# A graph layer: keys and gram of the attention move to the opening stage, duplicates are found in the merge

**Profile.** The page is one execution under the profiler, slowest core; times in us unless marked ns, Lnnn a source line. Parts: engine busy times, 40 slices in busy tenths (PEclk is TensorE's granted clock), DMA queues, the critical chain, the costliest instruction groups (busy, mean ns, idle before and its releaser), DMA issues. The chain is left out here.

```text
span 2552.8 us, 43663 instructions
## 1 busy us (share of the span) xinstructions
PE 2016.0 (79%) x10455; PEld 1649.5 (65%) x10455; DVE 1760.8 (69%) x5033; ACT 1476.2 (58%) x2519; POOL 1455.7 (57%) x983
## 2 busy tenths in 40 slices
PE   0048888899998888988978788877879367699978
PEld 0037777777776676776757575756667256488868
DVE  7338777788766666776767575766666266899845
ACT  1126666667776766777776757575757132366513
POOL 3118877778766666776656565756566454055500
PEclk9979999999999999999999999999999688699969
DMA  8798888888776777887768776868676963000012
GB/s 309 294 369 159 159 151 154 155 158 158 144 144 127 135 145 132 148 145 142 144 135 144 139 137 129 159 121 160 120 151 107 238 192 125 0 0 0 1 35 85
DMA packets 330428, 360.53 MB, mean 141 GB/s; under 512 B 35298, under 2 KB 294306, under 8 KB 330169
## 3 DMA queue, kind: packets, MB, share of 16 engines
q0 software_dynamic: 112896, 102.81, 33.1%
q1 hardware_dynamic: 206952, 225.15, 30.1%
q10 hardware_dynamic: 10384, 30.62, 3.1%
HBM read 196.98 MB, written 161.47 MB: 140 GB/s over the span
## 5 line engine op out<-in xcount | busy, mean ns | idle before, releaser
L637 POOL DMA_INDIRECT sums<-summed,out_idx x784 | 1237.2, 1578 | 665.5 <-ACT summed L883 373.8
L693 PE MATMUL bank<-wf,hidT 128*128 128x256 f32 x3136 | 822.1, 392 | 0.0
L693 PEld LDWEIGHTS bank<-wf,hidT 128*128 128x128 f32 x3136 | 560.6, 197 | 57.7
L875 ACT ACTIVATE hidT<-bank,bf 128x512 f32<-128x512 f32 x392 | 269.3, 687 | 387.1 <-PE bank L671 386.1
L1046 DVE TENSOR_TENSOR msg<-bank,gathered 128x512 f32<-128x512 f32 x392 | 270.6, 690 | 314.0 <-PE bank L693 255.2
L681 PE MATMUL bank<-window,spread 128*128 128x256 f32 x784 | 226.2, 371 | 259.0 <-DVE spread L1005 201.5
L1011 DVE TENSOR_TENSOR msg_low<-msg,msg_high 128x512 fp32r<-128x512 f32 x392 | 271.0, 691 | 139.6 <-ACT msg_high L895 133.2
L681 PEld LDWEIGHTS bank<-window,spread 128*128 128x128 f32 x784 | 132.2, 195 | 357.6 <-issue 179.4
L895 ACT ACTIVATE msg_high<-msg 128x512 fp32r<-128x512 f32 x392 | 245.9, 627 | 135.2 <-DVE msg L1046 134.1
L691 PE MATMUL bank<-gnn_bf_halves,ones 128*128 128x256 f32 x784 | 303.9, 388 | 0.0
L902 ACT ACTIVATE gathered<-bank 128x512 f32<-128x512 f32 x392 | 232.6, 593 | 92.6 <-issue 50.8
(11 more groups left out here) (266 smaller groups left out, 3198.9 us busy)
## 6 DMA issues: line engine op xcount, KB each, us to landing
window<-xn_halves SPq DMA_DIRECT2D x392, 128.0 KB
sums<-gate ACTq DMA_DIRECT2D x32, 800.0 KB, 19.9
src_row<-id_rows SPq DMA_DIRECT2D x98, 256.0 KB, 4.1
dst_row<-id_rows SPq DMA_DIRECT2D x196, 128.0 KB
attr<-attr_T SPq DMA_DIRECT2D x588, 40.0 KB
xn_stage<-xn_rows SPq DMA_DIRECT2D x21, 896.0 KB, 7.9
sums<-summed,out_idx POOLq DMA_INDIRECT x784, 5.2
res<-sums SPq DMA_DIRECT2D x14, 896.0 KB, 9.6
```

The lines of the kernel that those rows point to most:

```text
L637: nc.gpsimd.indirect_dma_start(g.sums_dram[k], bass.IndirectOffsetOnAxis(ap=out_idx[:, ET * c + t:ET * c + t + 1], axis=0), summed[c % 2][ ...
L693: mm = T.matmul(out, hidT[:, j // 2, f, ds((2 * (j % 2) + t) * P, P)], g.wf2[:, f, :], start=False, stop=f == CB - 1)
L875: A.activation(hidT[:, h, f, :], hps[:], ACT.Silu, bias=g.bf1[:, f:f + 1]).then_inc(hid_ready, 1)
```

**Starting point.**

| what | value |
|---|---|
| time, median of 3 (lowest to highest) | 2557.84 us (2551.3 to 2559.78) |
| profiled execution, its span | 2554.57 us, 2552.8 us |
| PE, DVE, ACT, POOL busy, share of the span | 79%, 69%, 58%, 57% |
| scatters (L637) in 160 to 200, 200 to 640, 1300 to 1700 us | 10, 216, 157 |
| idle of POOL before L637, 200 to 640 and 1300 to 1700 us | 97.3 us, 163.2 us |
| PE busy in 0 to 90, 700 to 1200, 2150 to 2552 us | 0, 435.80, 349.17 us |

**Computes.**

```python
xn = _layernorm(x)                                  # x: 6250 x 256
# messages over 100,000 edges, dst sorted, src random
filt = silu(rbf @ Wf1 + bf1) @ Wf2 + bf2            # rbf: 100000 x 20
agg = segment_sum(xn[dst] * filt, src)
# linear attention, 8 heads of 32
k = softmax(K, axis=nodes); context = k^T v         # K, Q, V = xn @ Wqkv
hgate = gelu((_layernorm(xn) * ln_g + ln_b) @ Wg1 + bg1)
mix = (Q context) * sigmoid(hgate @ Wg2 + bg2) @ Wproj + bproj
x = x + xn + batchnorm(mlp(agg)) + mix
x = x + slice_attention(_layernorm(x))
```

**Patch.** The opening stage now works group by group: it normalises in place, writes only the split halves, transposes the rows, makes K, keeps a running maximum, makes exponentials and a gram matrix of the group, and adds it to the sum, which is first scaled by the exponential of the maximum's change. It ends with the context and the query matrix. The loop's attention part makes only gate, query and output, spread over all chunks (56 places a group), and takes the second normalisation's scale from x. The gate is 1 + tanh(z/2), and the factor 0.5 is in the head mask. Two columns are added to the message: their merged sum tells, of powers of two by edge place, whether an edge is the first copy. Five chunks instead of one use two tables only; the other two tables are cleared inside the loop. In the diff, the three loops over groups are the opening's on TensorE, ScalarE and VectorE, in this order.

```diff
-FIRST_CHUNKS = 1
+FIRST_CHUNKS = 5
+FIRST_EXP = 127 + HALF_RANGE
+X_PARTS = (0, 1, 3, 5)
-PASS_CHUNKS = (4, 4, 6)
+PLACES = 4 * 14
+AT_HIDDEN = (6, 8)
+AT_SUM = (12, 13, 14, 15)
+AT_GATE = (24, 28, 32, 36)
+AT_QUERY = (26, 30, 34, 38)
+AT_PROJ = (42, 45, 48, 51)
...
+            for k in range(NG):
+                turn_x(k)
...
+                if k:
+                    turn_e(k - 1)
+                k_product(k)
...
+                else:
+                    gram_group(k - 1)
+            turn_e(NG - 1)
+            gram_group(NG - 1)
...
+            for k in range(NG):
+                if k:
+                    expo(k - 1)
+                copy_xT(k)
+                high_half(k)
+                if k + 2 < NG:
+                    root(k + 2)
...
+            for k in range(NG):
+                if k >= 2:
+                    add_group(k - 2)
+                if k + 2 < NG:
+                    row_stats(k + 2)
+                if k + 1 < NG:
+                    normalise(k + 1)
+                if k:
+                    copy_e(k - 1)
+                maxima(k)
...
+                V.tensor_reduce(neg_group[:], group_max[:], X, ALU.max, negate=True).then_inc(max_step, 1)
+                V.tensor_tensor(new[:], old[:], neg_group[:], ALU.min).then_inc(max_step, 1)
+                V.tensor_tensor(fade_log[:], new[:], old[:], ALU.subtract).then_inc(maxed, 1)
...
+                    op = V.scalar_tensor_tensor(out=gram_acc[:, f, :], in0=gram_acc[:, f, :], scalar=fade[k % 2][:, f:f + 1],
+                                                in1=gps[:, ds(f * C, C)], op0=ALU.mult, op1=ALU.add)
...
             def equal(i, p, j):
-                V.tensor_scalar(same[:, p, t, :], row, col, None, ALU.is_equal)
-                op = V.scalar_tensor_tensor(out=rank_scr[:, t, :], in0=row, scalar=col, in1=g.earlier[:],
-                                            op0=ALU.is_equal, op1=ALU.mult, accum_out=rank[:, t:t + 1])
+                V.tensor_tensor(same[:, p, 2 * j:2 * j + 2, :], src_row[:, p, ds(j * PC, PC)].rearrange("p (t n) -> p t n", n=P),
+                                g.src_f[:, ds(c * ET + 2 * j, 2)].unsqueeze(2).to_broadcast([P, 2, P]),
+                                ALU.is_equal).then_inc(same_ready, 1)
+            def out_rows(c, p, j):
+                dve.wait_ge(sum_ready, PAIRS * c + j + 1)
+                here = ds(c * ET + 2 * j, 2)
+                V.scalar_tensor_tensor(out=redirect[:, j % 2, :], in0=summed[p][:, ds(2 * j, 2), C], scalar=g.first_limit[:, 0:1],
+                                       in1=g.to_trash[:, here], op0=ALU.is_gt, op1=ALU.mult).then_inc(redirected, 1)
+                dve.wait_ge(redirected, PAIRS * c + j + 1)
+                V.tensor_tensor(out_idx[:, here], redirect[:, j % 2, :], g.src_f[:, here], ALU.add).then_inc(out_ready, 1)
...
             def scatter(c, j):
-                if j == 0:
-                    pool.wait_ge(out_ready, c + 1)
+                pool.wait_ge(out_ready, PAIRS * c + j + 1)
...
-                        mm = T.matmul(sps[:, ds(t * C, C)], same[:, p, 2 * j + t, :], half[:, j % 2, t, :],
+                        mm = T.matmul(sps[:, t, 0:XW], same[:, p, 2 * j + t, :], half[:, j % 2, t, :],
...
-                    A.activation(gate[:, f, ds(h * HC, HC)], bankK[:, 0:HC], ACT.Sigmoid,
-                                 bias=g.bg2[:, f:f + 1]).then_inc(k_free, 1)
+                    A.activation(gate[:, f, ds(h * HC, HC)], bankK[:, 0:HC], ACT.Tanh, scale=0.5,
+                                 bias=g.bg2h[:, f:f + 1]).then_inc(k_free, 1)
```

More of the change, by code:

```diff
@@ new lines, in opening, with rows_in, tokens_in @@
+def opening(nc, sem, sb, g):
+    x = sb("x_rows_a", [P, NT, C], F32)
+    halves = [sb(f"xn_halves{k}", [P, GT, 2, C], F32R) for k in range(2)]
+    e_node = sb("e_node", [P, GT, C], F32)
+    e_col = sb("e_col", [P, CB, GC], F32)
+    gram_acc = sb("gram_acc", [P, CB, C], F32)
+    gram = sb("gram", [P, CB, C], F32)
+    ctx_m = sb("ctx_m", [P, CB, P], F32)
+    head_mask = sb("head_mask", [P, P], F32)
+    var = sb("x_var", [P, NT], F32)
+    var2 = sb("xn_var", [P, NT], F32)
+    r2_rows = sb("r2_by_tile", [NT, P], F32)
+    group_max = sb("group_max", [P, CB, 2], F32)
+    neg_group = sb("neg_group", [P, CB], F32)
+    neg_max = [sb(f"neg_k_max{k}", [P, CB], F32) for k in range(2)]
+    fade_log = sb("fade_log", [P, CB], F32)
+    fade = [sb(f"fade{k}", [P, CB], F32) for k in range(2)]
+    k_part = [sb(f"k_part{k}", [P, CB, 2], F32) for k in range(2)]
+    k_both = sb("k_both", [P, CB], F32)
+    k_tot = sb("k_tot", [P, CB], F32)
+    k_inv = sb("k_inv", [P, CB], F32)
+    earlier = sb("earlier", [P, P], F32)
+    half_f = sb("half_f", [P, 1], F32)
+    trash_i = sb("trash_i", [P, 1], I32)
+    trash_f = sb("trash_f", [P, 1], F32)
+    ones_f = sb("ones_f", [BIAS_ROWS, P], F32)
+    wf1_raw = sb("wf1_raw", [SPAN, C], F32)
+    extremes = sb("extremes", [NCH, 2, PAIRS], F32)
+    ends_all = sb("ends_all", [P, 2, NW], F32)
+    widest = sb("widest", [1, 1], F32)
+    wide_f = lambda a: a[:].rearrange("p a b -> p (a b)")
+    ids = [wide_f(t)[0:NCH, 0:EC].bitcast(I32) for t in (e_node, e_col)]
+    ids16 = [wide_f(t)[0:NCH, EC:EC + EC // 2].bitcast(I16) for t in (e_node, e_col)]
+    late = halves[1][:].rearrange("p t k c -> p (t k c)").bitcast(F32)
+    src_i = late[:, 0:NCH * ET].bitcast(I32)
+    dst_w = late[:, NCH * ET:2 * NCH * ET]
+    x_in = [sem(f"x_in{k}") for k in range(len(X_PARTS))]
+    cols_in, cols_ready = sem("a_cols_in"), sem("a_cols_ready")
+    wf1_ready = sem("a_wf1_ready")
+    ids_in, ids_out = sem("a_ids_in"), sem("a_ids_out")
+    weights_in, halved = sem("a_weights_in"), sem("a_halved")
+    cleared, filled = sem("a_cleared"), sem("a_filled")
+    CLEAR_TAIL, CLEAR_WF1, CLEAR_BIAS, CLEAR_ONES, CLEAR_MASK, CLEAR_HEADS = 1, 2, 5, 6, 7, 11
+    FILL_ZEROS, FILL_SQUARES, FILL_IDENT, FILL_COLS, FILL_IDS = 1, 3, 4, 7, 9
+    ALL_WEIGHTS = 16 * len(g.weights) + 32 * len(g.biases)
+    win_turned, win_step = sem("a_win_turned"), sem("a_win_step")
+    rows_out, ends_in = sem("a_rows_out"), sem("a_ends_in")
+    stats, step = sem("a_stats"), sem("a_step")
+    std_ready, rstd_ready, xn_ready = sem("a_std_ready"), sem("a_rstd_ready"), sem("a_xn_ready")
+    high_ready, low_ready = sem("a_high_ready"), sem("a_low_ready")
+    halves_out = [sem(f"a_halves_out{k}") for k in range(2)]
+    turned, xT_ready = sem("a_turned"), sem("a_xT_ready")
+    k_made, k_max, k_exp = sem("a_k_made"), sem("a_k_max"), sem("a_k_exp")
+    max_step, maxed, faded = sem("a_max_step"), sem("a_maxed"), sem("a_faded")
+    e_turned, e_ready = sem("a_e_turned"), sem("a_e_ready")
+    gram_made, sum_step, gram_added = sem("a_gram_made"), sem("a_sum_step"), sem("a_gram_added")
+    fold, stage = sem("a_fold"), sem("a_stage")
+    mat, r2_step = sem("a_mat"), sem("a_r2_step")
+    spread_ab = sem("a_spread_ab")
+    m = g.mom
+    turn = [g.ps[0], g.ps[1]]
+    kps = g.ps[2:6]
+    side = g.ps[6]
+    gps = g.ps[7]
+    WIN_ENDS = 7
+    def rows_in(k):
+        return slice(k * GT, (k + 1) * GT)
+    def tokens_in(k, h):
+        return tail_cols(k, h) if k == NG - 1 else HC
@@ L193, in _ @@
[L193 to L200, removed]
[L201 to L203 removed]
+            G = nc.gpsimd
@@ new lines, in _, with root, copy_xT @@
+            act.wait_ge(filled, FILL_IDS)
+            for k in range(2):
+                act.dma_start(g.ids16_dram[:, k * EC:(k + 1) * EC], ids16[k]).then_inc(ids_out, 16)
+            def root(k):
+                act.wait_ge(step, MOMENT_STEPS * (k + 1))
+                here = m.rstd[:, rows_in(k)]
+                A.activation(here, here, ACT.Sqrt).then_inc(std_ready, 1)
+            def copy_xT(k):
+                for n in range(4):
+                    act.wait_ge(turned, 4 * k + n + 1)
+                    tiles = pair_tiles(n)
+                    A.activation(
+                        g.xT[:, :, ds(k * GC + n * 2 * P, len(tiles) * P)].rearrange("p f (t n) -> p f t n", n=P),
+                        turn[n % 2][:, 0:len(tiles) * C].rearrange("p (t f n) -> p f t n", f=CB, n=P),
+                        ACT.Copy).then_inc(xT_ready, 1)
@@ new lines, in _ @@
+            act.wait_ge(ids_out, 32)
+            for k in range(NG):
+                if k == 1:
+                    act.wait_ge(cols_ready, 1)
+                    act.wait_ge(win_turned, 1)
+                if k:
+                    expo(k - 1)
[3 more added lines that the diff above has]
+                    root(k + 2)
+            expo(NG - 1)
+            act.wait_ge(r2_step, 3)
+            A.activation(var2[:], var2[:], ACT.Sqrt).then_inc(spread_ab, 1)
@@ L255, in normalise @@
[L255 to L262, removed]
@@ L264, in _ @@
-            for k in range(len(parts)):
-                gather_stats(k)
-                if k:
[L267 to L275, removed]
+            V = nc.vector
@@ new lines, in row_stats, with normalise @@
+            def row_stats(k):
```

(208 more changed lines are left out.)

809 lines of the change are left out of this document (334 added, 475 removed).

**Predicted.** The prediction took TensorE to bound the kernel where the change acts, with GpSimd close behind. Opening 210 + loop 1570 + table waits 20 + rest 553 = 2353 us; it predicted 2350 us, range 2270 to 2440.

**Effect.** The kernel now needs 6.5% less time.

The kernel takes 2389.37 us (median of 4, 2387.63 to 2396.28) against 2556.4 us before (2551.3 to 2559.78): a ratio of 0.9353, 95% interval 0.9329 to 0.9378, faster by 167 us.

The account below looks back on a forecast made before the run.

Parts of the forecast that it names:

- even spreading: Message loop: output work, crowded into 42 chunks before, spreads over all 98 and adds some 0.3 us of TensorE a pair.
- The opening: Before the loop: seven groups in a chain, some 18 us of TensorE each; loop starts near 210 us instead of 165.
- TensorE bounds the kernel, GpSimd stands close behind: First pass of the loop: TensorE busy 355.79 of 400 us; GpSimd about 3.8 us of each 4.07 us pair.
- The loop's sum: Message loop: 392 pairs at 4.0 us take 1570 us instead of 1835, plus 20 us for scatters waiting on each other.
- Waiting on only two tables for five chunks: In the loop: with only two tables for five chunks, scatters wait on each other, costing 20 us.
- VectorE was not the bound, so the rank search pays only as slack: Loop: removing the search, 0.345 us for each of 784 tiles, frees 270 us of VectorE, paying only as slack.
- the tail: What follows the loop's end at about 2000 us: some 553 us, not touched by the change.
- The rival, 1.2 us of stall a pair by the scatter's later index: Loop: later index stalls VectorE and GpSimd 1.2 us a pair; loop 2040 us, kernel 2800 us; slower given 0.04.

**Why the prediction came out right, and what of it did not.**

The prediction was 2350 us with a range of 2270 to 2440; the kernel took 2389.37 us.

- **The main cause of the measured outcome is that TensorE's work left a loop which TensorE paces.** One of the two K products was dropped. The other, the gram matrix and the transposes went to an opening stage in which TensorE had been idle. TensorE's busy time in the loop fell from 1565.8 to 1374.3 us. Putting instructions of the same shapes and number back into the loop, and nothing else, added 158.7 us of busy time and made the loop 155 us longer (1589.2 to 1744.1), and the kernel took 2541.4 us. That is two thirds of the 236 us that came off the loop. Of the other 82 us, the rank search is some 21; the even spreading, the loads that are gone and the granted clock (0.99 against 0.95 to 0.98) were not told apart. The opening paid 68 us, so that 236 us off the loop became 167 us.
- **"TensorE bounds the kernel, GpSimd stands close behind" holds, closer than the prediction had it.** With half of the scatters left out the loop kept its steady pace (4.00 us a pair against 3.98) and the kernel took 2370.4 us. With the filter's bias product left out, 83.5 us of TensorE's busy time, the kernel took 2349.5 us, only 40 us less, as GpSimd then filled 992 of 1000 us. There are some 4% left before the second wall (3.98 us a pair against GpSimd's 3.8).
- **The loop's sum was right: 1570 + 20 = 1590 us forecast, 1589.2 us measured. That it came within 1 us is partly luck.** Between 600 and 1600 us, TensorE was busy for 3.45 us a pair instead of 3.6, but for 0.87 of the time instead of 0.9, and the two misses cancel (3.98 us a pair for 4.0). Waiting on only two tables for five chunks was put at 20 us. Their 20 pairs took 120 us where the steady pace gives 80, so 40 us; the next 23 chunks ran at 3.84 us a pair and made 13 us of it good. The clearing of the other tables runs in the same stretch, and the two weren't told apart.
- **"VectorE was not the bound, so the rank search pays only as slack" was the step that failed.** VectorE is indeed not the bound: with 175 us of it put back into the new loop the kernel took 22 us more. But slack was not free in the kernel before. With the search alone left out it took 61 us less (2558.0 to 2496.5): 24 us less in the first pass, 31 in the second, 6 in the third. In the first two, TensorE's wait for the one-hot matrix that VectorE makes in each pair fell from 87.6 to 53.1 us. In the third, where the output work is densest, it stayed (114.0 to 111.2). So an engine busy for 0.79 of the time (the first pass) can still hold up the one that paces. The forecast had no term for this in its sum.
- **The opening was the mis-sized term.** The loop was to start near 210 us, 45 us later than before; the first scatter came at 236.5 us, 68 us later. No sum leads to 210: the seven groups were taken as 126 us of TensorE in a chain, and a chain that ends at 210 with that length would begin at 84. The groups ran from about 41.8 us, the first normalisation, to 205 us. TensorE was busy for 122.7 us of these 163, so its work was sized well, and the waits and the slower clock in the chain were left out. By stretch, kernel after, columns as in the tables by stretch before:

```profile
75.00:100.00 25.00, 15.13 (x68) 11.06 (x67) 16.82 (x41) 8.99 (x17) 4.08 (x1) 0.80 0.63 243
100.00:125.00 25.00, 16.06 (x70) 11.31 (x69) 15.41 (x40) 8.99 (x17) 3.96 (x1) 0.84 0.21 82
175.00:200.00 25.00, 24.55 (x120) 19.12 (x119) 10.25 (x28) 10.13 (x24) 3.97 (x1) 1.00 0.71 276
```

  In the middle, groups come 26 to 28 us apart, with TensorE busy for 15 or 16 of 25 us at a clock of 0.80 to 0.84. The last one comes 16 us behind the one before, with TensorE nearly full. Then come context and query matrix (to 211 us) and the first loads and products of the loop (25 us more). With the opening forecast at 236 and the tail at the 560 us measured instead of 553, the same sum gives 2386 us, the span.
- **The rival, 1.2 us of stall a pair by the scatter's later index, did not come.** GpSimd waited for the index for 43.2 us in 1000, 0.17 us a pair. The program lets a scatter lag by up to eight pairs before the buffer of sums is needed again, which can take such a delay up; this was not tried.
- What the prediction called even spreading has no clean price. By the run with the work put back it is inside the some 60 us that neither TensorE's work nor the rank search explains. TensorE's idle time in the loop fell by 47 us in all. Crowding the new output work into 13 places of 56 cost 132 us, but in an order of work that the kernel before didn't have.

**What to carry to other kernels.**

Take the busy time of the pacing engine in the loop and ask which of its work can go to a stage where that engine idles: here the loop lost 192 us of it, and the opening got 68 us longer. When two engines stand within a few per cent of each other, relief of either gives little, and one relief alone names the wrong bound; relieve both in turn, and then add work to one and see whether time follows it one to one. Take the size of such a test from busy time of the engine and not from a sum of rows: matmul rows of 293 us were worth 83.5 us. And compare stages, not only whole times: a kernel that ends near the old time can get there with a longer opening and a shorter loop. Where engines hand a single bank back and forth in program order, leave more pairs between two claims than the consumer lags, as a stall also costs the clock behind it.

**What the hardware showed that I had not expected.**

Normalising seven tiles in the opening takes VectorE 2.35 us in some groups and 6 us in others. Timeline of the kernel after, an undisturbed group and one that meets GpSimd's subtraction of the low halves:

```profile
65.53 2.35 DVE L475 TENSOR_SCALAR x_rows_a<-x_rows_a,mom_mean,mom_rstd 128x256 f32<-128x256 f32 x7
...
88.22 5.99 DVE L475 TENSOR_SCALAR x_rows_a<-x_rows_a,mom_mean,mom_rstd 128x256 f32<-128x256 f32 x7
88.37 4.08 POOL L286 TENSOR_TENSOR xn_halves<-x_rows_a,xn_halves 128x1792 fp32r<-128x1792 f32 x1 [14.14 <-ACT xn_halves L418]
```

The longest of the 49 operations lasts 4055 ns against a median of 405 ns: VectorE doesn't slow down, it stands still for about as long as GpSimd's instruction lasts. Four of the seven groups are hit, in one operation each and by some 3.6 us, so about 14 us of VectorE in the opening's chain; how much of that reaches the end wasn't tried. The page "SBUF — State Buffer" of the Trainium skill (section "Who interferes with whom") has the two engines share a port pair as an exclusive lock, which `tensor_scalar` can take when it works through two ports, and which blocks the other for the whole instruction; by that rule, the trace agrees on the length of the wait. No run here shows through how many ports these operations worked. In the loop, scatters take 1.54 us in most rows and 1.61 us in the mean; whether the difference has to do with this wasn't tried.
